# Attention by pairs of token tiles, the maximum pass eight chunks further ahead, and the spectral input laid by columns

## The chip, the cores and the metric

One core of one Trainium2 chip runs the whole program. The metric is the device time in microseconds of one execution, median of the runs shown; a profiled execution gives the trace. Engines are TensorE (PE; its weight loads are PEld), VectorE (DVE), ScalarE (ACT), GpSimd (POOL) and the DMA queue of SyncE (SP).

## What is computed

Four images of 96 channels by 64 x 64 pixels (`x`, float32) go through four layers. Only the first layer's attention and the input of the third's spectral block are touched:

```
k, v, q   = kv_w @ norm(x), kv_w @ norm(x), q_w @ mean_2x2(norm(x))     # 3 heads of 32 channels
A[h]      = softmax over the 4096 tokens of (k[h]^T q[h] * 32**-0.5)    # 4096 x 1024 a head
out[h]    = v[h] @ A[h]                                                  # then spread back and projected
x         = x + proj(out) + depthwise_5x5(v)
...
h         = relu(bn(W1 @ norm(x)))            # 192 channels, then a DFT along the 4096 tokens,
                                              # a diagonal complex product, and back
```

## The kernel before

A loop over the four images runs eight phases one after the other. Each is a block in which every engine has its own queue of instructions, in the order in which they are written, and semaphores tie the queues together: group norm, attention (`attention_phase`), distribution, group norm, convolution, norm and FFN (`norm_ffn_phase` with `layer2`), spectral block (`spectral_phase`), norm and FFN. A phase ends before the next begins.

**Attention, early part.** VectorE normalises eight pieces of 512 columns into x_normed (L609). TensorE projects them in `groups` (`project`, L340): eight k pieces, two q pieces (which need the pooled image), eight v pieces (laid out for the 5 x 5 filter), and eight t groups, the tokens-by-channels v, four matmuls each (L360). Keys and queries are kept as two float16 parts; ScalarE writes the high one (`high`), VectorE the rest (`rest`), and SyncE stacks them with DMAs (L417, L423) so that one matmul of 96 rows makes a float32-like product.

The softmax takes its maximum over all tokens first. For each head and each of eight tiles of 128 queries (`MT`), TensorE makes the scores against eight chunks of 512 tokens (`max_product`, L452): 64 products a head, 192 in all, k = 0 to 191. Of each eight, VectorE reduces chunks 0, 3 and 6 from PSUM (L575); ScalarE copies the other five to float16 (L523), and VectorE folds them (`fold`: one step of two halves L582, two more L584, a reduction L585). The eighth fold of a head is followed by `close_max` (L590). 68 of the products stand between the projections (`early`), in four PSUM banks; from the 65th on a product uses bank 6 or 7 and waits for the reader of product k-2.

When a head's maxima are there, TensorE turns them into a row (`turn_row`, L478), and ScalarE copies the row under the query stack (`row`, L527): as a 97th row of the matmul it subtracts the maximum.

**Loop over token tiles.** 3 heads of 32 tiles of 128 tokens, T = 0 to 95. For tile T TensorE makes the scores (two matmuls of 512, L499), then half a weighing of the pair before (four float32 matmuls of 512 columns into 32 output rows each, two for v and two for the sums of the softmax, L466), then two products of the maximum pass (`beside`), for T = 0 to 61. ScalarE takes the exponent of a tile (L544) and copies chunks; VectorE reduces chunks, folds a group of eight at its end, and fills up with pieces of the depthwise filter (`filter_piece`, L268, the first four at L267), 84 an image. At a head's end `turn_row` stands behind the last tile's scores, and `close_sums` (L532 on ScalarE, L605 on VectorE) takes the accumulators out before the next head's first weighing.

**FFN and spectral block.** The FFN of layer 2 has a second set of jobs ("after"): the result is normalised again, turned by TensorE (L1118) and copied by ScalarE into x_normed as pixels in order (`lay`, L1207), eight copies of 512 columns. The spectral phase reads x_normed as a matmul's weights: `lift` (L1437) takes for each q of 32 the 128 pixels i*32+q, through the view `xt`, against 192 columns of W1, 32 matmuls an image, two passes each. Its results go into the first DFT (`first`, L1449).

## Time and profile before

| | us |
|---|---|
| median of 3 runs (2567.49 to 2574.01) | 2568.77 |
| the profiled execution, time | 2567.86 |
| the profiled execution, span from the first to the last instruction | 2566.6 |
| VectorE begins to normalise in the four images, at | 63.4, 697.8, 1322.0, 1946.3 |
| in the first image: first maximum product | 82.9 |
| row of head 0, 1, 2 copied, at | 132.5, 208.0, 281.4 |
| last sums taken out | 334.3 |
| first `lift` of the spectral phase | 524.7 |

The times from the third line down are from the timeline. An image takes 624 to 634 us; the attention phase is some 270 of them. The granted TensorE clock has a mean of 0.878 of full speed over the span; 0.5 is 1.2 GHz and 1.0 is 2.4 GHz. In a timeline a line may merge several instructions (x4), and its second number is the time from the first's start to the last's end; a matmul's duration holds its way through the array, so that matmuls that follow each other overlap.

### The profile page before, as it was taken

The page shows a single profiled execution, that of the slowest core. Times are in us where ns is not written, and L with a number is a line of the kernel's source. Part 1 is how long each engine was busy: PE and PEld are TensorE (multiplying, and loading weights), DVE is VectorE, ACT ScalarE, POOL GpSimd, SP SyncE. Part 2 cuts the span into 40 slices and gives each one's busy share as a digit, 9 for nine tenths or more (in the row PEclk, how much of TensorE's full clock was granted, in tenths as well). Part 3 has the DMA queues.
Part 4 walks back from the last instruction along what each step waited for, and adds up shares of the span by engine and source line. Part 5 has one row for each costly group of instructions (what it writes and reads, how often), then busy time and mean ns, then how long its engine had stood idle before and what let it go on. Part 6 is the DMA issues. An engine that isn't in the chain of part 4 may idle for free. (4 is left out here: it accounts for less than half of the span.)

```text
span 2566.6 us, 33305 instructions
## 1 busy us (share of the span) xinstructions
PE 2125.8 (83%) x12104; PEld 1191.4 (46%) x12104; DVE 1758.8 (69%) x2880; ACT 1340.8 (52%) x2632; POOL 163.2 (6%) x201
## 2 busy tenths in 40 slices
PE   0988978899689896889868889798986889779896
PEld 0422155589332214559824222566872321356795
DVE  3778975645668888475476888837647789865556
ACT  0577642535467763254446775425554677434464
POOL 1000010200100001030010000111001000011101
PEclk9789978888779998889876999798987799889887
DMA  5300000000130000000021000000013000000001
GB/s 160 71 1 1 1 1 1 1 1 1 51 71 1 1 1 1 1 1 1 26 58 39 1 1 1 1 1 1 1 32 91 1 1 1 1 1 1 1 1 50
DMA packets 14662, 43.24 MB, mean 17 GB/s; under 512 B 4950, under 2 KB 6583, under 8 KB 13848
## 3 DMA queue, kind: packets, MB, share of 16 engines
q1 hardware_dynamic: 14492, 41.01, 6.1%
q8 instruction: 102, 1.67, 0.3%
q14 instruction: 68, 0.56, 0.1%
HBM read 22.91 MB, written 6.29 MB: 11 GB/s over the span
## 5 line engine op out<-in xcount | busy, mean ns | idle before, releaser
L268 DVE SCALAR_TENSOR_TENSOR arena<-arena,lepew 96x1024 f32<-96x1024 f32 x384 | 475.0, 1273 | 0.0
L544 ACT ACTIVATE arena<-ps 128x1024 f32<-128x1024 f32 x384 | 392.5, 1022 | 73.5 <-PE ps L499 69.9
L466 PE MATMUL ps<-arena 128*32 128x512 f32 x1536 | 410.8, 615 | 1.9 <-DVE arena L605 1.5
L466 PE MATMUL ps<-arena,ones 128*32 128x512 f32 x1536 | 410.7, 615 | 0.0
L523 ACT ACTIVATE arena<-ps 128x512 f16<-128x512 f32 x480 | 277.8, 597 | 161.7 <-PE ps L452 161.3
L452 PE MATMUL ps<-arena,query_stack 96*128 96x512 f16 x768 | 271.1, 439 | 70.6 <-DVE partial_max L575 62.5
L575 DVE TENSOR_REDUCE partial_max<-ps 128x1 f32<-128x512 f32 x288 | 196.5, 687 | 164.8 <-PE ps L452 159.4
L499 PE MATMUL ps<-query_stack,arena 97*128 97x512 f16 x768 | 238.1, 392 | 5.6 <-ACT query_stack L527 5.6
L452 PEld LDWEIGHTS ps<-arena,query_stack 96*128 96x128 f16 x768 | 66.2, 107 | 364.5 <-DVE partial_max L575 193.7
L499 PEld LDWEIGHTS ps<-query_stack,arena 97*128 97x128 f16 x768 | 65.8, 100 | 173.9 <-issue 122.0
L1107 PE MATMUL ps<-centering,x_image 96*128 96x96 f32 x768 | 122.0, 312 | 25.7 <-DVE arena L1269 16.9
L1107 PEld LDWEIGHTS ps<-centering,x_image 96*128 96x128 f32 x768 | 116.9, 226 | 56.7 <-DVE arena L1269 39.2
L884 PE MATMUL ps<-arena,conv_high 128*96 128x512 f16 x288 | 117.8, 409 | 26.7 <-DVE arena L963 26.7
L466 PEld LDWEIGHTS ps<-arena 128*32 128x32 f32 x1536 | 56.3, 109 | 170.4 <-issue 110.3
L1337 POOL TENSOR_TENSOR x_image<-x_image,arena 96x512 f32<-96x512 f32 x64 | 75.8, 1187 | 737.9 <-DVE arena L1298 737.9
L1472 PE MATMUL ps<-arena,dft_second 128*128 128x192 f32 (+1 forms) x528 | 122.6, 354 | 0.0
L886 PE MATMUL ps<-arena,conv_low 128*96 128x512 f16 x288 | 116.7, 405 | 0.0
L937 ACT ACTIVATE arena<-ps 128x96 f32<-128x96 f32 x128 | 30.3, 251 | 161.7 <-PE ps L897 161.7
L799 ACT ACTIVATE arena<-arena,row_values 128x102 f32<-128x102 f32 x128 | 47.0, 369 | 122.9 <-DVE row_values L747 122.9
L819 POOL TENSOR_TENSOR arena<-arena,row_values 128x408 f32<-128x408 f32 x32 | 27.7, 867 | 1263.4 <-DVE row_values L754 1263.4
L1223 ACT ACTIVATE arena<-ps 128x1536 f16<-128x1536 f32 x64 | 92.9, 1452 | 21.5 <-PE ps L1142 19.1
L1472 PEld LDWEIGHTS ps<-arena,dft_second 128*128 128x128 f32 (+1 forms) x528 | 96.5, 204 | 12.3 <-issue 8.0
(198 smaller groups left out, 3857.1 us busy)
## 6 DMA issues: line engine op xcount, KB each, us to landing
arena<-arena SPq DMA_DIRECT2D x72, 128.0 KB, 2.3
arena<-in_x SPq DMA_DIRECT2D x20, 384.0 KB, 6.1
x_image<-in_x SPq DMA_DIRECT2D x4, 1536.0 KB, 9.3
out<-x_image SPq DMA_DIRECT2D x16, 384.0 KB, 3.0
dft_second<-in_tf SPq DMA_DIRECT2D x1, 3168.0 KB, 17.6
query_stack<-arena SPq DMA_DIRECT2D x36, 64.0 KB, 2.0
idft_first<-in_ui SPq DMA_DIRECT2D x1, 2112.0 KB, 16.2
arena<-in_ffw SPq DMA_DIRECT2D x4, 144.0 KB
```

What stands on the lines that cost most here:

```text
L268: return dve.scalar_tensor_tensor(out=dst, in0=src, scalar=m.lepew[:, tap:tap + 1], in1=dst, op0=ALU.mult, op1=ALU.add)
L452: pe.matmul(mbank(k), m.qs[0:C, h, mt * 128:(mt + 1) * 128], m.ks[0:C, h, ch * CH:(ch + 1) * CH], start=True, stop=True).then_inc(s["max_m ...
L466: ins = pe.matmul(acc(c, g), w, m.e[:, (2 * r + g % 2) % 4, c * CH:(c + 1) * CH], start=rr == 0, stop=rr == NT // 2 - 1)
L499: ins = pe.matmul(slot(T)[:, c * CH:(c + 1) * CH], m.ks[0:C + 1, h, t * 128:(t + 1) * 128], m.qs[0:C + 1, h, c * CH:(c + 1) * CH], start=T ...
L523: act.activation(m.mx[:, M % 2, i, :], mbank(k), ACT.Copy).then_inc(s["copied"], 1)
L544: act.activation(m.e[:, T % 4, :], slot(T), ACT.Exp).then_inc(s["exped"], 1)
L575: dve.tensor_reduce(m.pmax[:, M, 1 + i:2 + i], mbank(k), AX.X, ALU.max).then_inc(s["reduced"], 1)
L884: pe.matmul(conv_bank(j), m.conv_a[:, tap, :], stack_a[:, r0:r1, 1 + dx:1 + dx + HW], start=tap == 0, stop=False)
L886: pe.matmul(conv_bank(j), m.conv_b[:, tap, :], stack_b[:, r0:r1, 1 + dx:1 + dx + HW], start=False, stop=False)
L1107: ins = pe.matmul(centre_bank(n)[:, r * C:(r + 1) * C], chunk(g)[:, r * 128:(r + 1) * 128], m.center, start=True, stop=True)
L1223: act.activation(up16[g % 2], up_banks, ACT.Copy).then_inc(s["up"], 1)
L1472: ins = pe.matmul(out[:, i * H2:(i + 1) * H2], m.tf[rows, k, i0:i0 + 2 * R], g[t % 3][rows, i * H2:(i + 1) * H2], start=False, stop=i == l ...
```

## The change

Attention. The early projections are reordered to k, four v, q, four v, t, with k pieces in all eight PSUM banks. The maximum pass makes 72 products early, in whole eights, the first behind the last v group and one eight behind each t group. In the eight tiles of head 0, VectorE reduces chunks 0 and 4 and ScalarE copies six; in the others it stays 0, 3, 6 and five. The fold is cut in two: the step of two halves when its copies are there, and the rest (with the reduction) later.

The loop goes by 48 pairs r of tiles: scores of both tiles, two products, the whole weighing of the pair before, two more products, for r = 0 to 29. At the end of a head the row is turned behind the pair's scores, and that pair's four products come behind the weighing. Head 0's row uses banks 2 and 3. ScalarE puts two copies between a pair's exponents. VectorE's order in an even pair is a reduction, the rest of the fold before (and the head's maximum), a reduction, one filter piece; in an odd pair two filter pieces, the halves of the fold, a reduction; without products two filter pieces.

Spectral input. `lay` writes its 16 rows of 32 pixels so that x_normed holds pixel i*32+q at q*128+i, and `xt` reads 128 neighbouring columns.

```diff
-    DVES = (0, 3, 6)
+    LEAD = NCH
+    EARLY = NM + LEAD
+    PER_PAIR = 4
+    def reducers(M):
+        return (0, 4) if M < MT else (0, 3, 6)
...
     def by_dve(k):
-        return k % NCH in DVES
...
     def mbank(k):
-        b = 4 + k % 4 if k < NM else 6 + k % 2
+        b = 4 + k % 4 if k < EARLY else 6 + k % 2
         return m.ps[:, b * CH:(b + 1) * CH]
+    def row_bank(h):
+        b = 2 if h == 0 else 6
+        return m.ps[0:1, b * CH:b * CH + NQ]
     scale = HD ** -0.5
-    kq = [("k", j) for j in range(NCH)] + [("q", j) for j in range(NQ // CH)]
-    groups = kq + [("v", j) for j in range(NCH)] + [("t", j) for j in range(NT // 4)]
+    ks, vs = ([(kind, j) for j in range(NCH)] for kind in "kv")
+    groups = ks + vs[:4] + [("q", j) for j in range(NQ // CH)] + vs[4:] + [("t", j) for j in range(NT // 4)]
+    kq = [g for g, (kind, _) in enumerate(groups) if kind in "kq"]
+    banks = [g if g < 12 else g - 8 if g < 14 else (g - 14) % 4 for g in range(len(groups))]
+    banks[8:12] = range(4)
...
     def project(pe, g):
         kind, j = groups[g]
-        if g >= 4:
-            pe.wait_ge(s["rest"] if g - 4 < len(kq) else s["high"], g - 3)
+        before = [i for i in range(g) if banks[i] == banks[g]]
+        if before:
+            released(pe, before[-1])
         xc = m.xn[0:C, j * CH:(j + 1) * CH]
         if g < NCH:
             pe.wait_ge(s["normed"], g + 1)
-        if g == NCH:
+        if groups[g] == ("q", 0):
...
@@ -390,20 +420,17 @@
     def early(g):
-        first = sum(pairs(q) for q in range(g))
-        return list(range(2 * first, 2 * (first + pairs(g))))
-    def pairs(g):
-        i = g - len(kq) - 3
-        return 0 if i < 0 else 3 - (i % 2 and i > 1)
-    LEAD = 2 * sum(pairs(g) for g in range(len(groups))) - NM
-    def beside(T):
-        k = NM + LEAD + 2 * T
-        return [k, k + 1] if k < HEADS * NM else []
+        i = g - (len(groups) - EARLY // NCH)
+        return range(NCH * i, NCH * (i + 1)) if i >= 0 else ()
+    def beside(r):
+        k = EARLY + PER_PAIR * r
+        return list(range(k, k + PER_PAIR)) if k < HEADS * NM else []
+    PAIRS = TT // 2
+    EXTRA = range(1, 30, 2)
+    PER_HEAD = PAIRS // HEADS
...
-                if k >= NM:
-                    read(pe, k - 2)
-                elif k >= 4:
-                    read(pe, k - 4)
+                if k >= 4:
+                    read(pe, k - (4 if k < EARLY else 2))
...
+            def score(T):
                 h, t = T // NT, T % NT
                 if T >= 2:
                     pe.wait_ge(s["exped"], T - 1)
@@ -499,16 +487,61 @@
                     ins = pe.matmul(slot(T)[:, c * CH:(c + 1) * CH], m.ks[0:C + 1, h, t * 128:(t + 1) * 128],
                                     m.qs[0:C + 1, h, c * CH:(c + 1) * CH], start=True, stop=True)
                 ins.then_inc(s["scored"], 1)
-                if t == NT - 1 and h + 1 < HEADS:
-                    turn_row(h + 1, min(NM + LEAD + 2 * T, HEADS * NM) - 1)
...
+            def weigh(r):
+                h, rr = r // PER_HEAD, r % PER_HEAD
+                pe.wait_ge(s["exped"], 2 * r + 2)
+                for c in range(2):
+                    if rr == 0 and h > 0:
+                        pe.wait_ge(s["summed0"] if c == 0 else s["summed1"], h)
+                    for g in range(4):
+                        t = 2 * rr + g % 2
+                        w = m.vt[:, t, h * HD:(h + 1) * HD] if g < 2 else m.ones[:, 0:32]
+                        ins = pe.matmul(acc(c, g), w, m.e[:, (2 * r + g % 2) % 4, c * CH:(c + 1) * CH],
+                                        start=rr == 0, stop=rr == PER_HEAD - 1)
+                ins.then_inc(s["weighed"], 1)
+            def turn_row(h, last):
+                pe.wait_ge(s["negmax"], h + 1)
+                if h > 0:
+                    read(pe, last - 1)
+                    read(pe, last)
+                for i in range(MT):
+                    ins = pe.transpose(row_bank(h)[:, i * 128:(i + 1) * 128],
+                                       m.nmax[:, h * MT + i:h * MT + i + 1], m.ident)
+                ins.then_inc(s["row_mm"], 1)
+            for g in range(len(groups)):
+                project(pe, g)
+                for k in early(g):
+                    max_product(k)
+            pe.wait_ge(s["high"], len(groups))
+            turn_row(0, EARLY - 1)
+            pe.wait_ge(s["ones"], 16)
+            for h in range(HEADS):
+                pe.wait_ge(s[f"qstack{h}"], 16 * 3)
+            for r in range(PAIRS):
+                h, rr = r // PER_HEAD, r % PER_HEAD
+                last = rr == PER_HEAD - 1 and h + 1 < HEADS
+                score(2 * r)
+                score(2 * r + 1)
+                if last:
+                    turn_row(h + 1, min(EARLY + PER_PAIR * r, HEADS * NM) - 1)
+                if not last:
+                    for k in beside(r)[:2]:
+                        max_product(k)
+                if r > 0:
+                    weigh(r - 1)
+                if last and beside(r):
                     pe.wait_ge(s["row"], h + 2)
-                for k in beside(T):
+                for k in beside(r)[0 if last else 2:]:
                     max_product(k)
-            weigh(TT // 2 - 1, 0)
-            weigh(TT // 2 - 1, 1)
+            weigh(PAIRS - 1)
...
+            def exponent(T):
                 act.wait_ge(s["scored"], T + 1)
                 if T >= 4:
                     act.wait_ge(s["weighed"], (T - 4) // 2 + 1)
                 act.activation(m.e[:, T % 4, :], slot(T), ACT.Exp).then_inc(s["exped"], 1)
-                if t == NT - 1 and h + 1 < HEADS:
+            row(0)
+            for r in range(PAIRS):
+                h, rr = r // PER_HEAD, r % PER_HEAD
+                exponent(2 * r)
+                if rr == PER_HEAD - 1 and h + 1 < HEADS:
                     row(h + 1)
-                if t == 1 and h > 0:
+                else:
+                    for k in beside(r)[:2]:
+                        copy_chunk(k)
+                exponent(2 * r + 1)
+                if rr == 0 and h > 0:
                     close_sums(h - 1)
-                for k in beside(T):
+                for k in beside(r)[0 if rr == PER_HEAD - 1 and h + 1 < HEADS else 2:]:
                     copy_chunk(k)
             close_sums(HEADS - 1)
...
-            def fold(M):
-                n = NCH - dve_has(NCH - 1)
+                M = k // NCH
+                i = reducers(M).index(k % NCH)
+                dve.wait_ge(s["max_mm"], k + 1)
+                dve.tensor_reduce(m.pmax[:, M, 1 + i:2 + i], mbank(k), AX.X, ALU.max).then_inc(s["reduced"], 1)
+            def before(M):
+                return act_has(M * NCH - 1) if M else 0
+            def fold_halves(M):
+                half = copies(M) // 2
                 v = m.mx[:, M % 2, :, :]
-                dve.wait_ge(s["copied"], (M + 1) * n)
-                link(dve.tensor_tensor(v[:, 0:n // 2, :], v[:, 0:n // 2, :], v[:, n // 2:n // 2 * 2, :], ALU.max))
+                dve.wait_ge(s["copied"], before(M) + 2 * half)
+                link(dve.tensor_tensor(v[:, 0:half, :], v[:, 0:half, :], v[:, half:2 * half, :], ALU.max))
+            def fold_rest(M):
...
+            def finish(M):
+                fold_rest(M)
+                if (M + 1) % MT == 0:
+                    close_max(M // MT)
...
-            for g in range(4):
+            for i, g in enumerate(kq):
                 rest(dve, g)
-                if g % 2:
-                    pool_half(dve, link, g // 2, s["pooled"])
-            for g in range(len(groups)):
-                if 4 <= g < len(kq):
-                    rest(dve, g)
-                for k in early(g)[::2]:
-                    max_step(k)
-            for h in range(HEADS):
-                for t in range(NT):
-                    T = h * NT + t
-                    k = (beside(T) or [0])[0]
-                    if t == 1 and h > 0:
-                        close_sums(h - 1)
-                    if k:
-                        max_step(k)
-                        if not beside(T + 1):
-                            fold(HEADS * MT - 1)
-                            close_max(HEADS - 1)
-                    for _ in range(T % 4 != 3 if k else 1 + (T % 8 == 0)):
-                        if done[0] < HERE:
-                            filter_piece()
-            while done[0] < HERE:
-                filter_piece()
+                if i in (1, 3):
+                    pool_half(dve, link, i // 2, s["pooled"])
+            for M in range(EARLY // NCH):
+                mine = [M * NCH + i for i in reducers(M)]
+                reduce_chunk(mine[0])
+                if M > 0:
+                    fold_halves(M - 1)
+                reduce_chunk(mine[1])
+                if M > 0:
+                    finish(M - 1)
+                for k in mine[2:]:
+                    reduce_chunk(k)
+            fold_halves(EARLY // NCH - 1)
+            for r in range(PAIRS):
+                h, rr = r // PER_HEAD, r % PER_HEAD
+                mine = [k for k in beside(r) if by_dve(k)]
+                M = (EARLY + PER_PAIR * r) // NCH
+                if rr == 0 and h > 0:
+                    close_sums(h - 1)
+                if not mine:
+                    if r == (HEADS * NM - EARLY) // PER_PAIR:
+                        finish(HEADS * MT - 1)
+                    filters(2)
+                elif r % 2 == 0:
+                    reduce_chunk(mine[0])
+                    finish(M - 1)
+                    reduce_chunk(mine[1])
+                    filters(1)
+                else:
+                    filters(2 if r in EXTRA else 1)
+                    fold_halves(M)
+                    reduce_chunk(mine[0])
+            filters(HERE)
             close_sums(HEADS - 1)
             dve.wait_ge(s["filtered"], HERE)
     ph.clear()
@@ -1204,7 +1263,10 @@
                     return
                 g = jobs[n][1]
                 act.wait_ge(s["turned"], n + 1)
-                act.activation(m.xn[0:C, g * CH:(g + 1) * CH], turn_bank(n), ACT.Copy).then_inc(s["laid"], 1)
+                rows = CH // LOW
+                by_column = m.xn[0:C, :].rearrange("p (q i) -> p i q", q=LOW)
+                act.activation(by_column[:, rows * g:rows * (g + 1), :],
+                               turn_bank(n).rearrange("p (i q) -> p i q", q=LOW), ACT.Copy).then_inc(s["laid"], 1)
             def leave_down(g):
                 if not 0 <= g < G:
@@ -1383,7 +1445,7 @@
     mixed = [take(W) for _ in range(3)]
     mids = hs
-    xt = m.xn[0:CA, :].rearrange("p (i q) -> p q i", q=PB)
+    xt = m.xn[0:CA, :].rearrange("p (q i) -> p q i", q=PB)
     xq = m.x[:, :].rearrange("p (i q) -> p i q", q=PB)
     z_put = z.rearrange("p (h k a q) -> p h k a q", h=2, k=R, a=2)
```

## Rows read from the trace of the kernel before

**Rows 1.** The page, busy time of each engine over the whole span
```profile
PE 2125.8 (83%) x12104; PEld 1191.4 (46%) x12104; DVE 1758.8 (69%) x2880; ACT 1340.8 (52%) x2632; POOL 163.2 (6%) x201
```

**Rows 2.** Busy time by stretches: from:to, us, engines with instructions, granted clock, DMA
```profile
82.90:132.50 49.60, 44.74 (x148) 23.83 (x148) 35.16 (x60) 29.01 (x54) 0.00 (x0) 0.61 0.31 71
101.00:132.50 31.50, 28.64 (x98) 17.55 (x97) 20.98 (x36) 16.15 (x30) 0.00 (x0) 0.50 0.00 1
716.80:763.30 46.50, 38.17 (x148) 20.40 (x148) 34.77 (x60) 28.46 (x54) 0.00 (x0) 0.74 0.33 76
...
142.00:203.90 61.90, 56.32 (x337) 13.03 (x336) 53.26 (x71) 47.23 (x63) 0.00 (x0) 1.00 0.00 1
203.90:211.00 7.10, 4.56 (x24) 1.34 (x28) 3.91 (x8) 2.67 (x4) 0.00 (x0) 0.76 0.00 0
...
285.00:331.00 46.00, 45.63 (x300) 7.98 (x292) 40.46 (x36) 30.99 (x31) 0.00 (x0) 1.00 0.01 1
```

**Rows 3.** Timeline, one group of eight in the loop: start, us, engine, line, operation
```profile
182.17 1.02 ACT L544 ACTIVATE arena<-ps 128x1024 f32<-128x1024 f32 x1
...
184.97 0.60 PE L452 MATMUL ps<-arena,query_stack 96*128 96x512 f16 x2
...
185.39 0.69 DVE L575 TENSOR_REDUCE partial_max<-ps 128x1 f32<-128x512 f32 x1
...
186.00 0.68 DVE L582 TENSOR_TENSOR arena<-arena 128x1024 f16<-128x1024 f16 x1
...
186.72 0.89 DVE L584 TENSOR_TENSOR arena<-arena 128x512 f16<-128x512 f16 x2
...
188.24 1.27 DVE L268 SCALAR_TENSOR_TENSOR arena<-arena,lepew 96x1024 f32<-96x1024 f32 x1
...
189.43 0.68 DVE L575 TENSOR_REDUCE partial_max<-ps 128x1 f32<-128x512 f32 x1
...
190.16 0.10 PEld L452 LDWEIGHTS ps<-arena,query_stack 96*128 96x128 f16 x1 [1.17 <-DVE partial_max L575]
...
191.09 1.02 ACT L544 ACTIVATE arena<-ps 128x1024 f32<-128x1024 f32 x1
```

**Rows 4.** Timeline, token tiles with no products beside them
```profile
289.51 9.65 DVE L268 SCALAR_TENSOR_TENSOR arena<-arena,lepew 96x1024 f32<-96x1024 f32 x8
...
290.69 0.60 PE L499 MATMUL ps<-query_stack,arena 97*128 97x512 f16 x2
...
291.23 0.62 PE L466 MATMUL ps<-arena 128*32 128x512 f32 x2
...
292.23 0.60 PE L499 MATMUL ps<-query_stack,arena 97*128 97x512 f16 x2
```

**Rows 5.** Timeline, end of the first head
```profile
203.95 1.02 ACT L544 ACTIVATE arena<-ps 128x1024 f32<-128x1024 f32 x1
...
206.44 1.53 PE L478 MATMUL ps<-identity,neg_max 128*1 128x128 f32 x8 [2.59 <-DVE neg_max L590]
...
211.06 1.02 ACT L544 ACTIVATE arena<-ps 128x1024 f32<-128x1024 f32 x1
```

**Rows 6.** Timeline of TensorE, last part before the loop over token tiles
```profile
107.84 1.86 PE L360 MATMUL ps<-wv,x_normed 96*128 96x96 f32 x8
109.49 2.77 PE L452 MATMUL ps<-arena,query_stack 96*128 96x512 f16 x6
...
130.60 1.87 PE L478 MATMUL ps<-identity,neg_max 128*1 128x128 f32 x8 [2.11 <-DVE partial_max L575]
```

**Rows 7.** Groups of instructions, ScalarE's copies: busy us, mean ns, idle before
```profile
L1546 ACT ACTIVATE arena<-ps 96x512 f32<-96x512 f32 x60 | 62.3, 1052 | 1.5 <-PE ps L1484 1.5
...
L1207 ACT ACTIVATE x_normed<-ps 96x512 f32<-96x512 f32 x32 | 18.3, 583 | 2.3 <-PE ps L1118 2.3
```

**Rows 8.** Timeline of TensorE, spectral phase: strided weights, then contiguous ones
```profile
532.25 1.97 PE L1437 MATMUL ps<-w1a,x_normed 97*128 97x192 f32 x8
...
569.86 0.81 PE L1472 MATMUL ps<-arena,dft_second 128*128 128x192 f32 x4
```

78 lines of the change are left out of this document (23 added, 55 removed).

## The prediction

> **What bounds the kernel now.** I read the page first: TensorE is busy 83% of the span, VectorE 69%, ScalarE 52% [rows 1]: no engine is full. The four images repeat one pattern, so I cut one image into stretches. In the early part of attention, from the first product of the maximum pass to the turned row, the granted clock is 0.61 of full in the first image (0.50, the level of 1.2 GHz, throughout its last 31.5 us) and 0.74 in the second; the third and fourth lie between [rows 2]. In the loop over token tiles the clock is at its upper level, 2.4 GHz, TensorE is busy 56.3 of 61.9 us and VectorE 53.3: neither is saturated, so the order of waits decides. After the maximum pass has run out TensorE is busy 45.6 of 46 us and is the bound [rows 2].
>
> The timeline of one group of eight chunks shows the wait. Four exponents take 182.17 to 191.09, 8.92 us. Three follow each other at about 1.97 us, the fourth comes 3.08 us later. VectorE reduces chunk 0 at 185.39, folds the previous group until 188.24, filters, and only at 189.43 reduces chunk 3; the product that needs this bank waits 1.17 us and starts at 190.16 [rows 3]. A group of eight is therefore VectorE's chain closed over TensorE, not TensorE's work.
>
> At the end of a head the exponent after 203.95 comes at 211.06, where 2.23 us is the mean of the loop (8.92/4): 4.9 us are lost, since the transposes of the maximum stand in TensorE's queue behind a fold that ends at 206.44 [rows 5].
>
> **Main loop, groups of eight.** Unit prices, all at full clock. From a product's start to its reduction 0.42 (184.97 to 185.39); reduction to the next linked step 0.61; first fold step 0.72; the remaining fold with its reduction 1.52 (186.72 to 188.24); one filter piece 1.19; from the start of a reduction to the product that needs the bank 0.74 (189.43 to 190.16 and the load) [rows 3]. Scores of one tile and the step to the weighing take 0.54, half a pair's weighing 1.00 [rows 4]. A product is 0.21, a score matmul the same, so the work of a half weighing is 0.85 and its two changes of kind cost 0.11 and 0.14.
>
> The new VectorE order in a group is reduce 0, rest of the fold, reduce 3, three filters, halves of the fold, reduce 6. Chunk 0 of the next group uses the bank of chunk 6 and waits for its reduction, which is last. Counted from the start of product 0: 0.42 to reduce 0. Product 3 comes after product 1 (0.22), the change (0.32), eight weighing matmuls (1.85) and product 2 (0.22), so reduce 3 starts at 2.61+0.42 = 3.03, though VectorE is free at 0.42+0.61+1.52 = 2.55. Then 0.60, three filters 3.57, halves 0.72 and 0.74 to the next product 0: 3.03+0.60+3.57+0.72+0.74 = 8.66 us. TensorE alone would need 2 x (8 x 0.2135 + 1.71 + 0.25) = 7.3, so it idles about 1.3 in front of product 0. The old stall in front of chunk 5 goes; **the reduction of chunk 6 behind three filters is late next.** ScalarE has four exponents and five copies; its copies stand between the exponents, so an exponent can be held by a product, but the second exponent of the held pair ends some 2.2 us after product 0 and is wanted after 3.3: covered. If that cover goes, each tenth adds to the group.
> Before, 62 tiles have products beside them, 15.5 groups; after, 30 pairs, 15 groups: 15.5 x 8.92 = 138.3, 15 x 8.66 = 129.9, **-8.4 us an image**. Bounds: VectorE's durations with no wait, 7.5, gives -26; no gain per group, 8.92, gives -4.5. I take 8.66, the chain.
>
> **Tiles with no products beside them.** A tile takes 1.533 now (290.69 to 292.23) [rows 4]. In pairs the two changes of kind (0.25) come once a pair: 4 x 0.2135 + 1.71 + 0.25 = 2.81 instead of 3.07. Exponents (two of about 0.92 apart) and two filters (2.39) fit below that. 34 x 1.533 = 52.1 against 18 x 2.81 = 50.6: **-1.5**. 81 filter pieces stand in the pairs, 3 more behind: VectorE has done 39 in some 47 us, inside the 50.6, so they cost nothing; without that cover they cost 1.19 each.
>
> **Ends of heads.** The maximum is eight chunks ahead, so the fold that closes a head ends a whole pair earlier and the transposes find it done. They cost their own 1.2 us. But then four products stand in a row behind the row's copy and the second exponent; and the closing of the sums is the first thing on VectorE's queue in the next pair, behind a weighing which itself stands behind product 0. Following that chain, reduce 0 starts at 12.7 where 8.66 is regular, and reduce 3 wins 0.5 back: 3.6 us. The second end has no products: 1.2. Before 4.9 and, as an estimate, half of it: 2.5. **-2.6**. The first pair runs at the low clock (+1.3) and nothing waits for the last group's reduction (-1.3): together 0.
>
> **Early part.** The three projections' stretch up to the query stack hangs on VectorE's normalise, pool and rest, which stay. What moves: all v projections but one run before the products, 72 products instead of 68 come in eights, ScalarE copies six of eight. At the low clock six products take 2.77 with a tail (0.426 each), a t group 1.65 [rows 6]: a group of eight is 5.06, and 8 x 5.06 + 3.4 = 43.9 from the first product to the transposes. Before, that is 47.7 (82.90 to 130.60) in the first image and 44.6 in the second (46.5 to the row, less the 1.9 of the transposes), about 45.9 in the mean [rows 2, 6]. At the full clock VectorE's chain (0.61+1.0+0.60+1.52, a fold step of three halves put at 1.0) with some waits gives 4.0, so 36. With the clock's present mix 41.4. All low is -2.0, the present mix -4.5; I take **-3.3**, the t groups now coming at once being what speaks for the low side. The 2.1 us wait for the maximum in front of the transposes at 130.60 goes [rows 6].
>
> **Spectral input.** Sixty-four loads an image read 128 float32 columns 128 bytes apart: eight matmul passes take 1.97 with a tail of 0.38, 0.227 apart. With contiguous weights of the same size and the same 192 columns, four passes take 0.81, 0.162 apart [rows 8]. 48 of them save 0.06 each at full clock, the first 16 only in the images that start at full clock, about half: -3.4. The price is on ScalarE: eight copies into x_normed take 583 ns now; the nearest strided write from PSUM is the 96x512 copy at 1052 [rows 7]. Three to four of the eight are in the chain that ends the phase: +1.5 (between 0 and +4). Sum **-1.9**, ends -3.4 and +0.6.
> The page "TensorE: Matmul & The Clock Gate", section LDWEIGHTS, of the Trainium skill puts a load at its number of columns and nothing else, which would make the first term nothing and leave the phase 1.5 us longer; the trace disagrees [rows 8], since the same 128 columns keep the passes 0.227 apart strided and 0.162 contiguous. The Trainium skill's "ScalarE: Activation LUTs" (What ACT_TABLE_LOAD costs) gives one element a cycle for every function; by that the strided copies would stay at 583 ns and the sum would be 6 us lower; the row at 1052 ns for the same shape speaks against it [rows 7].
>
> **Sum.** -8.4-1.5-2.6-3.3-1.9 = -17.7 us an image, four images -70.8. The profiled execution took 2567.86 us (its span is 2566.6); minus 70.8 is 2497.1. The median of the runs, 2568.77, is 0.9 above the profiled one, which is less than I can tell; I say 2497.
>
> **The rivals.**
> *TensorE-bound loop.* If reduction 6 isn't what product 0 waits for (shorter filters, or slack in the order that I don't see), a group takes 7.5: 60 groups x 1.16 = 70 less, 2427. Against it: the bank and the queue order are written in the code. 0.08.
> *The clock returns early.* Products in unbroken eights at the low clock leave TensorE without a gap; if it goes back to full, the early part takes 36: another 6.6 us an image, 2471. Against: from 101 to 132.5 it was busy 28.6 of 31.5 us and stayed at 0.50 [rows 2]. 0.15.
> *Gains stay on paper.* The loop's groups stay at 8.9 because ScalarE's copies hold an exponent, and the early part is all low: 2497 + 15 + 5 = 2517, up to 2535 with ends of heads as before. 0.15.
> *The weight load goes by columns alone*, the other side of the spectral term: no gain from contiguous loads, 3.4 an image, 2511. 0.04, since the rows speak against it. It is the rule of the Trainium skill's page on TensorE told above.
> *Slower: the main loop loses the clock.* Where TensorE idles 1.3 us in front of product 0 in one piece, and more at the ends of heads, the granted clock can fall and the group become TensorE's at half speed: 14.7 against 8.66, 6 us each. Above 12 of the 60 groups the kernel is slower than before; with 20 it stands at 2617. For it: at the end of the first head, where TensorE idles over 2 us, the granted clock is 0.76 in a stretch of 7.1 us [rows 2, 5]. Against: the loop holds full clock through its present 1.2 us stalls [rows 2, 3]. 0.05.
> *The forecast case*, 2480 to 2512: 0.53.
>
> **Numbers.** Range 2458 to 2528: it takes in the clock case and most of the paper case, and leaves out the TensorE-bound and the slow one. A measurement tells about 0.3% (8 us) from no change. Faster by more 0.91, within it 0.03, slower 0.06.
>
> **What would show it.** Right: in a group of eight the product of chunk 0 waits for VectorE's reduction about 1.3 us and exponents come four in 8.66; the wait in front of chunk 5 is gone; tiles at the end come at 1.4 each; the transposes wait for no maximum; loads of x_normed take about 190 ns, the copies about 1050. Wrong: groups at 7.5 or 8.9, a granted clock near 1.0 in the early part, low clock stretches inside the loop, or a second exponent that scores wait for.

## The result, and the profile after

The changed kernel takes 2467.6 us (median of 4 runs, 2452.38 to 2485.53), beside 2571.39 us for the kernel before on the same chip. The ratio is 0.960, 95% interval 0.9533 to 0.9667: faster by 104 us in the medians, where 71 were predicted; the prediction's range holds it. All ratios here are over the executions of a kernel that lie within 1.5% of its fastest, which leaves out two runs of one kernel below and one of another; medians are over all. The profiled execution took 2485.53 us, span 2484.2: 82.4 us less than the profiled one of before. The comparison that follows is between these two executions, in mean us of the four images, from the timelines:

| stretch of an image | before | after | | predicted |
|---|---|---|---|---|
| normalise to first product | 19.1 | 20.35 | +1.2 | 0 |
| first product to row copy of head 0 | 47.8 | 38.15 | -9.7 | -3.3 |
| row copy to last sums | 201.8 | 188.2 | -13.6 | -12.5 |
| last sums to first `lift` | 188.75 | 193.0 | +4.25 | +1.5 |
| `lift` phase | 29.6 | 25.1 | -4.5 | -3.4 |
| `lift` to the next image | 138.7 | 140.4 | +1.7 | 0 |

Together -20.6 an image, -82.4 in four. The page's busy line answers to [rows 1]:

```profile
PE 2050.9 (83%) x12104; PEld 1202.6 (48%) x12104; DVE 1745.3 (70%) x2848; ACT 1344.2 (54%) x2664; POOL 162.4 (7%) x201
```

The instructions of TensorE are the same in number, and it is busy 75 us less: part of the gain is clock, part the shorter loads of the spectral block. The windows of the early part, first product to row, of the first, second and fourth image (from:to, us, busy us of PE, PEld, DVE, ACT, POOL, then granted clock, DMA share, GB/s), answer to [rows 2]:

```profile
84.80:120.40 35.60, 28.84 (x144) 14.70 (x144) 31.64 (x53) 30.04 (x62) 0.00 (x0) 0.98 0.43 99
...
688.90:724.50 35.60, 28.80 (x144) 14.66 (x144) 31.64 (x53) 30.06 (x62) 0.00 (x0) 0.98 0.43 99
1898.40:1944.10 45.70, 44.12 (x144) 24.01 (x144) 32.27 (x53) 31.83 (x62) 0.00 (x0) 0.55 0.34 77
```

Three images run it at the upper level of the clock, the fourth at the lower for 41.0 of its 45.7 us. VectorE's busy time is nearly the same in both; 10.1 us lie between them. The timeline of a group of eight in the loop, after, answers to [rows 3] (start, us, engine, line, operation, idle before and its releaser):

```profile
139.71 0.69 DVE L618 TENSOR_REDUCE partial_max<-ps 128x1 f32<-128x512 f32 x1
...
140.46 0.61 PE L477 MATMUL ps<-arena,query_stack 96*128 96x512 f16 x2 [1.14 <-DVE partial_max L618]
140.89 0.69 DVE L618 TENSOR_REDUCE partial_max<-ps 128x1 f32<-128x512 f32 x1 [0.48 <-PE ps L477]
...
141.50 0.88 DVE L636 TENSOR_TENSOR arena<-arena 128x512 f16<-128x512 f16 x2
...
142.41 0.69 DVE L637 TENSOR_REDUCE partial_max<-arena 128x1 f32<-128x512 f16 x1
...
143.50 0.69 DVE L618 TENSOR_REDUCE partial_max<-ps 128x1 f32<-128x512 f32 x1 [0.40 <-PE ps L477]
...
144.11 3.66 DVE L268 SCALAR_TENSOR_TENSOR arena<-arena,lepew 96x1024 f32<-96x1024 f32 x3
...
147.69 0.68 DVE L628 TENSOR_TENSOR arena<-arena 128x1024 f16<-128x1024 f16 x1
148.41 0.69 DVE L618 TENSOR_REDUCE partial_max<-ps 128x1 f32<-128x512 f32 x1
...
149.16 0.61 PE L477 MATMUL ps<-arena,query_stack 96*128 96x512 f16 x2 [1.14 <-DVE partial_max L618]
```

From product to product 140.46 to 149.16, 8.70 us. VectorE's order is the predicted one: reduction of chunk 0, rest of the fold, reduction of chunk 3, three filter taps, halves of the fold, and at 148.41 the reduction of chunk 6, for which TensorE stands idle 1.14 us. The end of the first head (answering to [rows 5]) and two pairs without products ([rows 4]), same timeline:

```profile
187.81 1.03 PE L515 MATMUL ps<-identity,neg_max 128*1 128x128 f32 x8
...
188.88 1.01 ACT L560 ACTIVATE query_stack<-ps 1x1024 f16<-1x1024 f32 x1 [0.45 <-PE ps L515]
...
264.07 1.04 PE L487 MATMUL ps<-query_stack,arena 97*128 97x512 f16 x4
...
266.90 1.04 PE L487 MATMUL ps<-query_stack,arena 97*128 97x512 f16 x4
```

The transposes wait for no maximum, where they waited 2.59 us; a pair without products takes 2.83. Of the spectral phase, the groups of the loads and of the copies (busy us, mean ns, idle before), then the timeline, answer to [rows 7, 8]. The first line is that of the strided loads before:

```profile
L1437 PEld LDWEIGHTS ps<-w1a,x_normed 97*128 97x128 f32 x256 | 61.0, 313 | 4.6 <-issue 4.6
...
L1499 PEld LDWEIGHTS ps<-w1a,x_normed 97*128 97x128 f32 x256 | 43.0, 198 | 7.3 <-issue 6.5 <-ACT arena L1626 0.7
...
L1268 ACT ACTIVATE x_normed<-ps 96x512 f32<-96x512 f32 x32 | 31.9, 1036 | 0.3 <-PE ps L1177 0.3
```

```profile
513.20 1.47 PE L1499 MATMUL ps<-w1a,x_normed 97*128 97x192 f32 x8
```

Eight passes take 1.47 instead of 1.97 us. And the stretch from the last sums to the first `lift`, in which the change touches only the copies, in the third and fourth image:

```profile
1516.70:1711.80 195.10, 156.61 (x858) 110.52 (x859) 128.42 (x239) 79.04 (x227) 28.95 (x36) 0.82 0.00 1
2133.20:2321.70 188.50, 147.66 (x859) 104.18 (x859) 128.43 (x239) 79.09 (x227) 28.86 (x36) 0.86 0.00 1
```

The same work of VectorE and ScalarE, 6.6 us apart, with TensorE busy 9 us more at the lower mean clock. This is where part of the gain was given back.

### The profile page after: what moved, and what is told of

Its sections match the earlier page's. It is cut to its first block and busy times, and to the rows that moved or that the text cites. A ratio compares the mean times of both kernels' runs of the same rounds, so it can differ in the third digit from the quotient of the medians.

```text
span 2484.2 us, 33369 instructions
## 1 busy us (share of the span) xinstructions
PE 2050.9 (83%) x12104; PEld 1202.6 (48%) x12104; DVE 1745.3 (70%) x2848; ACT 1344.2 (54%) x2664; POOL 162.4 (7%) x201
## 5 line engine op out<-in xcount | busy, mean ns | idle before, releaser
L268 DVE SCALAR_TENSOR_TENSOR arena<-arena,lepew 96x1024 f32<-96x1024 f32 x384 | 466.6, 1274 | 0.0
L575 ACT ACTIVATE arena<-ps 128x1024 f32<-128x1024 f32 x384 | 386.3, 1024 | 58.6 <-PE ps L487 55.5
L503 PE MATMUL ps<-arena 128*32 128x512 f32 x1536 | 368.9, 602 | 0.0
L503 PE MATMUL ps<-arena,ones 128*32 128x512 f32 x1536 | 368.8, 602 | 0.0
L556 ACT ACTIVATE arena<-ps 128x512 f16<-128x512 f32 x512 | 281.6, 603 | 140.4 <-PE ps L477 133.3
L477 PE MATMUL ps<-arena,query_stack 96*128 96x512 f16 x768 | 247.7, 412 | 88.4 <-DVE partial_max L618 77.6
L618 DVE TENSOR_REDUCE partial_max<-ps 128x1 f32<-128x512 f32 x256 | 176.7, 690 | 103.2 <-PE ps L477 100.4
L487 PE MATMUL ps<-query_stack,arena 97*128 97x512 f16 x768 | 204.9, 390 | 4.8 <-ACT query_stack L560 4.8
L503 PEld LDWEIGHTS ps<-arena 128*32 128x32 f32 x1536 | 73.1, 109 | 194.6 <-issue 187.0
L1188 PE MATMUL ps<-arena,w2q 128*96 128x512 fp8e5 x192 | 70.1, 485 | 41.5 <-DVE arena L1351 41.5
```

The source lines that it names most:

```text
L268: return dve.scalar_tensor_tensor(out=dst, in0=src, scalar=m.lepew[:, tap:tap + 1], in1=dst, op0=ALU.mult, op1=ALU.add)
L477: pe.matmul(mbank(k), m.qs[0:C, h, mt * 128:(mt + 1) * 128], m.ks[0:C, h, ch * CH:(ch + 1) * CH], start=True, stop=True).then_inc(s["max_m ...
L487: ins = pe.matmul(slot(T)[:, c * CH:(c + 1) * CH], m.ks[0:C + 1, h, t * 128:(t + 1) * 128], m.qs[0:C + 1, h, c * CH:(c + 1) * CH], start=T ...
L503: ins = pe.matmul(acc(c, g), w, m.e[:, (2 * r + g % 2) % 4, c * CH:(c + 1) * CH], start=rr == 0, stop=rr == PER_HEAD - 1)
L556: act.activation(m.mx[:, M % 2, i, :], mbank(k), ACT.Copy).then_inc(s["copied"], 1)
L575: act.activation(m.e[:, T % 4, :], slot(T), ACT.Exp).then_inc(s["exped"], 1)
```

## The experiments

The theory at the outset: the loop is VectorE's chain closed over the bank of chunk 6; and the clock of the early part is decided by something at or before its first product, not by its length. The rivals stand with each run. "First product to row" is always the early part as in the table. The runs were made in sets on several chips, each with the kernel before beside it (medians 2566.72 to 2577.51 us), so kernels of two sets compare better by their ratios than by their medians.

**The two halves of the change apart.** The kernel before with the spectral edit alone:

```diff
-                act.activation(m.xn[0:C, g * CH:(g + 1) * CH], turn_bank(n), ACT.Copy)...
+                act.activation(by_column[:, rows * g:rows * (g + 1), :], ..., ACT.Copy)...
...
-    xt = m.xn[0:CA, :].rearrange("p (i q) -> p q i", q=PB)
+    xt = m.xn[0:CA, :].rearrange("p (q i) -> p q i", q=PB)
```

> The kernel before with the spectral edit alone (columns laid by the copy, contiguous loads). Theory: the lift phase loses 3.8 us in an image that starts at full clock and the slow copies give back about 1.5, so 2.4 us an image, some 10 us, 2561. Rival (a load costs by its columns alone): nothing in the lift, the copies' price remains, 2575 or more. Loads of x_normed about 190 ns instead of 313, the copies about 1050 ns instead of 583.

Measured 2551.44 us, ratio 0.9897 (0.9829 to 0.9965). Three of four `lift` phases take 24.6 us, as in the changed kernel. The median fell by 26 us, where the shorter loads less the slower copies make some 3 us an image, 12 in all; the rest must lie in parts without an edit, and no trace places it.

The changed kernel with that edit undone:

> The changed kernel with the spectral edit undone. Theory: the attention edit has nearly the whole gain; about 10 us slower than the changed kernel, 2470 to 2490 by how many images keep the full clock in the early part. Rival: the two halves share the gain, then over 2500.

Measured 2494.6 us, ratio 0.9682 (0.9627 to 0.9737), just above what was expected. 0.9897 x 0.9682 is 0.958: the halves add up to the change, attention some three quarters by these medians. In its profiled execution three images of the early part are at the lower clock and the fourth at the upper, the other way round than in the changed kernel, with the same code there (the first and the fourth):

```profile
83.10:129.60 46.50, 45.00 (x144) 24.28 (x144) 32.27 (x53) 31.81 (x62) 0.00 (x0) 0.52 0.33 76
1924.60:1959.80 35.20, 28.48 (x144) 14.52 (x144) 31.62 (x53) 30.02 (x61) 0.00 (x0) 0.99 0.43 101
```

**Balance of reductions in the early part.** VectorE takes chunks 0, 3 and 6 in head 0's tiles too, as it did before:

```diff
-        return (0, 4) if M < MT else (0, 3, 6)
+        return (0, 3, 6)
```

> The changed kernel with VectorE reducing chunks 0, 3 and 6 in head 0 too, so that ScalarE copies five instead of six: the split of the work undone, the order of projections and products kept. By VectorE's chain an early group of eight takes 0.61+0.72+0.60+1.52+0.60 = 4.05 plus the tail of waits, about 4.9 at full clock instead of 3.95. Theory (density keeps the clock): TensorE is then busy under half of the time, the granted clock falls to 0.50 with the t groups in every image as in the kernel before, and the early part, first product to row, takes about 46 us in all four images: 2500. Rival (the unbroken eights keep it): the clock stays at 1.00 and the part takes about 42: 2485 to 2490.

Measured 2435.77 us, ratio 0.9487 (0.9422 to 0.9552): not slower. The clock stayed up in all images but for 10 us in the third, and an early part takes 36.7 us instead of 35.6:

```profile
83.40:120.10 36.70, 28.46 (x144) 13.39 (x144) 34.31 (x61) 28.84 (x54) 0.00 (x0) 1.00 0.42 96
```

Neither expectation held: 42 and 46 us were both too long. The share of work between the two engines is worth 1 us an image, and the new share isn't needed for the upper level. In the third image the clock falls at 2.2 us behind the first product and is back at 12.5, while TensorE is at work throughout:

```profile
1273.50:1283.80 10.30, 10.30 (x35) 5.86 (x34) 7.45 (x13) 6.96 (x14) 0.00 (x0) 0.50 0.83 190
```

**The chain of the loop.** One filter tap of the odd pairs is put behind the reduction of chunk 6:

```diff
                 else:
-                    filters(2 if r in EXTRA else 1)
+                    filters(1)
                     fold_halves(M)
                     reduce_chunk(mine[0])
+                    filters(1)
```

> The changed kernel with one of the two filter pieces of an odd pair moved behind the reduction of chunk 6. Theory (product 0 of the next eight waits for that reduction, behind three filters): the reduction comes 1.19 us earlier, VectorE has no wait left in the group and its own chain, 0.61+1.52+0.60+3.57+0.72+0.60 = 7.6 to 7.7 us, is the group in place of 8.69: 60 groups x 1.0 = 60 us less, 2405 to 2415. Rival (the order of ScalarE's copies and exponents, or TensorE's own 7.34, holds the group): 8.2 or more, under 30 us.

Measured 2427.91 us, ratio 0.9402 (0.9336 to 0.9468). The timeline of VectorE's part of a group:

```profile
149.99 0.68 DVE L628 TENSOR_TENSOR arena<-arena 128x1024 f16<-128x1024 f16 x1
...
150.71 0.69 DVE L618 TENSOR_REDUCE partial_max<-ps 128x1 f32<-128x512 f32 x1
...
151.32 1.27 DVE L268 SCALAR_TENSOR_TENSOR arena<-arena,lepew 96x1024 f32<-96x1024 f32 x1
151.45 0.11 PEld L477 LDWEIGHTS ps<-arena,query_stack 96*128 96x128 f16 x2 [0.55 <-DVE partial_max L618]
...
157.60 0.68 DVE L628 TENSOR_TENSOR arena<-arena 128x1024 f16<-128x1024 f16 x1
```

And the busy time of one group:

```profile
149.99:157.60 7.61, 7.55 (x50) 2.14 (x50) 7.51 (x11) 6.54 (x10) 0.00 (x0) 1.00 0.01 2
```

149.99 to 157.60 is 7.61 us a group, with VectorE at work without a wait, and row copy to last sums takes 175.5 to 176.1 us, 12 less than after. The same VectorE work, one tap moved: the chain over chunk 6's bank was the bound, as the prediction said. The time falls by 40 us in the medians, to above the expected 2405 to 2415, where the loop gives 49; in its profiled execution the early part is partly or all low in all four images.

**What decides the clock of the early part.** In the changed kernel TensorE is idle in front of its first product, waiting for the query stack. Its row in the second and in the fourth image:

```profile
688.92 1.04 PE L477 MATMUL ps<-arena,query_stack 96*128 96x512 f16 x4 [1.16 <-DMA query_stack<-arena]
```

```profile
1898.37 0.82 PE L477 MATMUL ps<-arena,query_stack 96*128 96x512 f16 x3 [1.16 <-DMA query_stack<-arena]
```

The same wait, then 35.6 us in the one and 45.7 in the other. I took the wait away by work with no effect on the result: the last v projection is issued three times.

```diff
-            ins = pe.matmul(pbank(g), m.wv[:, :], xc, start=True, stop=True)
+            for _ in range(1 + 2 * (j == NCH - 1)):
+                ins = pe.matmul(pbank(g), m.wv[:, :], xc, start=True, stop=True)
```

> The changed kernel with the last v projection made three times over in the same bank (same values), so that TensorE works through the wait for the query stack, which is 1.2 to 1.5 us of idle time in front of the first product. Theory (that gap is what lets the clock fall, after which the mix of products and t groups never raises it): full clock in the early part in all four images and in all timed runs, 35.6 us from first product to row each, 2450 with little spread. Rival (the gap does not decide, the clock's phase against the stretch does): some images still low for about 41 us, runs scattered over 2450 to 2490.

Measured 2437.93 us, ratio 0.9496 (0.9466 to 0.9526). TensorE's timeline has no wait ahead of the products, and all four images are at the upper level up to their last 3 us (the first and the last shown):

```profile
81.48 2.31 PE L388 MATMUL ps<-x_normed,wv 96*96 96x512 f32 x5
83.70 2.66 PE L478 MATMUL ps<-arena,query_stack 96*128 96x512 f16 x8
```

```profile
83.70:119.40 35.70, 29.00 (x145) 14.73 (x144) 31.63 (x53) 30.54 (x62) 0.00 (x0) 0.96 0.43 99
...
1877.90:1913.50 35.60, 28.83 (x145) 14.67 (x143) 31.63 (x53) 30.50 (x63) 0.00 (x0) 0.98 0.42 98
```

Next, the q projections ahead of all v, which was meant to bring the first product forward (the projections then take four PSUM banks in turn):

```diff
-    groups = ks + vs[:4] + [("q", j) for j in range(NQ // CH)] + vs[4:] + ...
+    groups = ks + [("q", j) for j in range(NQ // CH)] + vs + ...
```

> The changed kernel with the two q projections put back in front of the v projections (banks by turns of four). Theory (the four v projections in front of them hold the query stack up): the first product comes 19.0 to 19.5 us after the first normalise instead of 20.4 to 21.1 at full clock, 1 to 1.5 us an image, about 5 us in all, below what the clock's scatter lets the median tell. Rival (the DMA of the stack sets it): no change of that distance.

Measured 2440.13 us, ratio 0.9523 (0.9493 to 0.9553). The first product didn't come forward: it starts 20.3 us behind the first normalise in the first image and 23.5 in the others, since the wait now lies ahead of the q projections and the eight v projections fill TensorE up to the first product. Both views of that distance fell. But the wait just ahead of the first product is gone here too, and the clock is up in the early part of all four images. In the last three it falls at the earlier wait, of 1.9 to 2.0 us, and is back 5.3 us ahead of the first product:

```profile
83.40:119.20 35.80, 28.96 (x145) 14.71 (x143) 31.63 (x53) 30.55 (x63) 0.00 (x0) 0.97 0.42 96
```

The other direction: the first product also waits for the second head's stacks.

```diff
                     pe.wait_ge(s[f"kstack{h}0"], 16 * 3)
+                if k == 0:
+                    pe.wait_ge(s["qstack1"], 16 * 3)
+                    pe.wait_ge(s["kstack10"], 16 * 3)
```

> The changed kernel with the first max product waiting for the second head's stacks too (queries and the first half of its keys), so that the idle time ahead of it grows from about 1.5 us to 3 us or more. Theory (a gap there lets the clock fall): the early part is at the low level in all four images, first product to row 44 to 46 us, the time 2485 to 2505 us. Rival (the clock's fall there depends on something else, and the gap's length does not matter): images at the full clock remain, 35.6 us each plus the gap, and the time stays at 2455 to 2480 us.

Measured 2496.1 us, ratio 0.9704 (0.9618 to 0.9791): 28 us slower than the changed kernel in the medians, of which some 15 are the longer wait itself. The wait is 5.4 to 5.9 us, and no image begins its early part at the upper level; the first is low throughout, the third is back at the upper level after 28.7 us and the fourth after 18.5, against the expectation of four low images:

```profile
87.83 1.44 PE L480 MATMUL ps<-arena,query_stack 96*128 96x512 f16 x3 [5.86 <-DMA arena<-arena]
```

```profile
87.80:135.00 47.20, 45.97 (x144) 24.61 (x144) 32.27 (x53) 31.89 (x61) 0.00 (x0) 0.50 0.26 60
1920.50:1961.00 40.50, 35.83 (x144) 18.70 (x144) 31.90 (x53) 30.89 (x61) 0.00 (x0) 0.75 0.31 70
```

Does the wait ahead of the first product explain the old kernel too? There the v projection ahead of its first product is issued three times (the edit of the tripled projection, with `j == 3` in place of the last).

> The kernel before, with the v projection that stands ahead of its first max product issued three times (the same values into the same bank), so that TensorE is not idle before that product. Theory (idle time just ahead of the first product is what lets the clock fall, whatever the order of the work): the early part of the kernel before stays at the full clock until its t groups at least; its low-clock time falls from 24 to 38 us per image to under 15, first product to row goes from 47 to 40 us or less, and the time is 2540 us or less. Rival (the idle time that the row and the t groups bring in the old order is enough by itself): low-clock time stays over 20 us per image, and the time within 10 us of the kernel before.

Measured 2575.04 us, ratio 1.0008 (0.9968 to 1.0047). The rival held in the time, and in the low stretches all but held: two images have 18.6 and 19.3 us low, where it asked for over 20. The early part of the first image, in two windows, and TensorE's waits up to the fall:

```profile
84.60:100.00 15.40, 11.99 (x48) 4.84 (x46) 13.37 (x24) 12.75 (x25) 0.00 (x0) 1.00 0.85 196
100.00:132.80 32.80, 29.77 (x101) 18.59 (x101) 21.59 (x38) 16.41 (x31) 0.00 (x0) 0.50 0.06 15
```

```profile
91.63 0.82 PE L453 MATMUL ps<-arena,query_stack 96*128 96x512 f16 x3 [1.32 <-DVE partial_max L576]
...
95.86 1.47 PE L453 MATMUL ps<-arena,query_stack 96*128 96x512 f16 x5 [0.61 <-DVE partial_max L576]
...
100.08 0.61 PE L453 MATMUL ps<-arena,query_stack 96*128 96x512 f16 x1 [1.25 <-DVE partial_max L576]
```

The clock now holds past the first products, and falls at 100.0, behind waits of 1.32, 0.61 and 1.25 us among the products. In the other three images it falls 16 to 26 us behind the first product, in two of them only after two more waits of 1.15 and 1.08 us; 18.6 to 32.7 us an image are low, beside 24.1 to 38.3 in the kernel before. Two images of the kernel before, the third and the fourth, behave alike with their first wait of 1.49 us in place: they fall 16.0 and 16.4 us behind the first product, behind the same three waits. At the full clock the new order has no wait longer than 0.62 us before the one ahead of its transposes (the changed kernel, first image):

```profile
116.82 0.39 PE L477 MATMUL ps<-arena,query_stack 96*128 96x512 f16 x1 [0.62 <-DVE partial_max L618]
118.64 1.28 PE L515 MATMUL ps<-identity,neg_max 128*1 128x128 f32 x6 [1.43 <-DVE neg_max L643]
```

So the old order loses the clock of the early part with or without the first wait, in four images of four; the new order can keep it. That is the clock gain of the change. That the waits among the products make the old order fall is read from these rows; no run took them away one by one. The Trainium skill's "TensorE: Matmul & The Clock Gate" (A second HAM failure mode: psum-queue depth-cycling) says that frequent short idle times between groups of matmuls make the clock fall and return, with no long wait for a DMA; these three rows agree.

**The copies of the spectral input.** The loads stay contiguous, and the copies write whole rows (the pixels then stand in another order):

```diff
-                act.activation(by_column[:, rows * g:rows * (g + 1), :], ..., ACT.Copy)
+                act.activation(m.xn[0:C, g * CH:(g + 1) * CH], turn_bank(n), ACT.Copy)
```

> The changed kernel with the copies into x_normed writing in rows again while the loads still read neighbouring columns; the spectral phase thus works on pixels in another order and its output is another, the amount of work is the same. Theory: the copies go from 1040 back to 583 ns and the end of the FFN phase comes 1.5 us an image sooner, 6 us in all. Rival (ScalarE has slack there): the copies shorten but the distance from the last copy's job to the first load does not change by more than 0.5 us.

Measured 2478.93 us, ratio 0.9664 (0.9632 to 0.9695), of which the untouched early part took its share. In place of the total I read the end of the phase: from the fifth copy to the first load 3.43 us instead of 4.11 (in all four images, but for one of the changed kernel). The group of the copies, mean 583 ns as before:

```profile
L1266 ACT ACTIVATE x_normed<-ps 96x512 f32<-96x512 f32 x32 | 18.3, 583 | 2.3 <-PE ps L1177 2.3
```

Strided copies cost 0.68 us an image, 1.1 in the third image of the changed kernel, which is at the lower clock there. This lies between the two expectations of 1.5 and of at most 0.5.

**Together.** Filter tap moved and projection tripled:

> Both edits that have each brought something, together: the filter taps behind the second part of the fold's reduction in odd pairs, and the last v projection issued three times so that TensorE does not stand idle ahead of the first max product. If the two gains are independent (theory), first product to row measures 35.6 us in all four images as with the projection tripled alone, first row to sums 175 to 176 us as with the filter moved alone, and the time is 2385 to 2400 us. Rival: the shorter loop leaves the clock's state elsewhere so that the early part falls back to 44 us or more in some images; then 2405 to 2430 us.

Measured 2423.16 us, ratio 0.9419 (0.9347 to 0.9491). Both local expectations came true (35.7 to 35.8 and 176.0 to 176.6 us in every image), the total did not. Its second image between last sums and `lift` shows why:

```profile
877.50:1072.50 195.00, 156.58 (x858) 110.50 (x858) 128.41 (x239) 79.04 (x227) 28.95 (x36) 0.82 0.00 1
```

Three images of four have 195.0 to 195.1 us there and 136 to 141 behind the `lift`, where the run with the q projections first has 188.4 to 188.6 in all four and 126 to 131. Those up to 16 us an image have no edit in them. I had reckoned from the median of the filter run, whose untouched parts were short, and not from its rows.

The same with three reducers early:

> As e8, with chunks 0, 3 and 6 reduced by VectorE in the early part too (11 ScalarE copies per two tiles become 10). Theory: at the full clock this balance is worth 1 us per image or nothing, as VectorE's and ScalarE's shares in the early part are nearly even: within 6 us of e8. Rival: VectorE becomes the limit of the early part, which then takes 37 us or more: 5 to 10 us slower than e8.

Measured 2407.9 us, the median of four runs; the ratio 0.929 (0.9205 to 0.9375) is that of the two shortest, 2381.55 and 2396.38 us, and by the median it would be 0.937. The early parts take 36.7 to 37.2 us. The intervals of this run and the one before overlap, so that it is no slower is all that stands.

Last, the version the runs point to, with no repeated work: q first, tap moved, three reducers.

> The version that the runs point to, without repeated work: the q projections ahead of all v projections (no idle time of TensorE just ahead of the first product, as in e6), the filter taps behind the second part of the reduction in odd pairs (as in e4), chunks 0, 3 and 6 on VectorE throughout (as in e3). Independent gains (theory): first product to row 36 to 37 us with less than 5 us low in all images, first row to sums 175 to 176 us, and the windows between 188 and 195 us as in the other runs; from e6's 2440 less 4 x 12 us of loop: 2385 to 2405 us. Rival (the later first product and the shorter loop shift the low stretches into the spectral part and the windows): 2405 to 2430 us, with both parts untouched by the edits at their longer durations (195 and 141 us).

Measured 2421.51 us (6 runs, 2398.04 to 2423.72), ratio 0.9381 (0.9343 to 0.942). The early part is at the upper level in all images up to its last 3 us, the loop at 175.9 to 176.6 us; between last sums and `lift` three images of four take 193.6 to 194.4 us. The rival's total held.

```profile
679.20:716.00 36.80, 28.48 (x145) 13.37 (x143) 34.35 (x61) 29.32 (x55) 0.00 (x0) 1.00 0.40 93
```

It is 6% faster than the kernel before and, by the intervals, faster than the changed kernel. It isn't shown to be faster than the moved tap alone (0.9402, 0.9336 to 0.9468). Of its three edits only the moved tap is shown to gain by itself in a part that repeats to about 1 us.

## Why the prediction was right, and where it was not

*The whole.* The forecast was -17.7 us an image and the profiled execution has -20.6, and so near a total is partly luck. The terms of the early part, of row to sums and of the `lift` phase were together 8.6 us too small; 5.7 us came back in the later first product and in stretches without an edit, for which the sum had almost nothing. Which level the early part has differs from image to image, at 10 us each, and the changed kernel with the spectral edit undone drew three low images where the changed kernel drew one.

*Main loop.* Right, term by term: 8.69 to 8.70 us a group for 8.66, TensorE's idle time 1.14 for 1.3, caused by the instruction named as late next. With the tap moved a group takes 7.61, VectorE's own work without a wait, for which the prediction's bound was 7.5. TensorE alone, 7.3, was not reached by either kernel, so the TensorE-bound rival was wrong.

*Tiles without products.* Right: 2.83 for 2.81 a pair.

*Ends of heads.* Direction right, size -4.5 instead of -2.6 (the stretch's -13.6 less -7.9 for the groups and -1.2 for the pairs). The transposes wait no more; the end of the second head cost more before than the half of the first that I gave it. From exponent 60 to 68 the timeline has 17.6 us before, of which two tiles with products and six without are 13.7: 3.9, not 2.5. The remaining 0.5 isn't placed.

*Early part.* The step that failed. The sum took -3.3, between all low and the present mix; measured -9.7. The duration at the low clock was right, 43.9 to the transposes (44.6) and 45.8 to the row (45.7). That at the full clock, 36, was also one to the transposes, which start at 33.8 there and the row's copy at 35.6, so it was 2.2 too long; this makes 1.6 of the 6.4 us missing. The larger part is which of the two holds: one image of four is low, where the -3.3 amounts to more than three. The argument "busy 28.6 of 31.5 us and stayed at 0.50" came from a stretch already low; it shows that the low level can last under work, which the fourth image repeats (busy 44.12 of 45.70, 0.55). It says nothing of what makes the clock fall. The rival "the clock returns early" had 2471 at 0.15; the median is 2467.6. Its time came true, its mechanism only in part: in the three images at the upper level the clock doesn't return, it doesn't fall. In the fourth it does return, after 41.0 us, too late to gain.

*A step left out.* The first product is 1.2 us later; I had put this stretch at no change. In the new order the q projections stand behind four v projections, and eight v projections stand ahead of the first product instead of four. With q first it came no earlier, so which of the two sets the delay stays open.

*Spectral input.* Loads 198 ns for about 190, copies 1036 for about 1050. The passes brought -3.8 an image at the same full clock (28.4 to 24.6) for -3.4; the copies cost 0.68 for 1.5, perhaps since TensorE's transposes cover part of their chain. Net about -3 for -1.9. Both rules of the Trainium skill weighed there fail by these rows. By "TensorE: Matmul & The Clock Gate" (LDWEIGHTS) a load goes by its column count alone; 128 columns took 313 and 198 ns. By "ScalarE: Activation LUTs" (What ACT_TABLE_LOAD costs) every ACTIVATE takes one element a cycle; the strided copies did not stay at 583 ns.

*Slower by a lost clock in the loop.* Didn't happen: the loop is at the low level for 8.7 to 10.2 us an image, 12.7 to 13.5 before. In the changed kernel all of it lies behind the row of head 0, where before 3.4 us also lay at the end of the first head; 1.14 us of idle time a group doesn't bring the clock down.

*Untouched parts.* The sum had nothing for them. They took back 6 us an image in the profiled execution, of which 0.7 are the copies. The profiled execution is the slowest of the four runs, so 82 us is less than the 104 of the medians; in which stretch the other runs are shorter no trace shows.

## What to carry to other kernels

Where the instruction that another engine waits for stands behind movable work on its own engine, put that work behind it: one filter tap moved was worth 12 us an image, more than any fine balance. Price a stretch at both levels of TensorE's clock, then ask what idle time of TensorE precedes and interrupts it, for a stretch that is low shows only that low can last. With parts that shift by up to 16 us an image with no edit in them, judge an edit by its own stretch, and build a sum from rows of one execution, never from another kernel's median.

## What was not expected of the hardware

Counted over the profiled executions in the new order, image by image: with no idle time just ahead of the first product the early part began at the upper level and stayed there, up to its last 3.3 us, in 20 images of 20 (five kernels); with 1.2 to 1.6 us of it in 9 of 20 (five kernels); with 5.4 us or more in none of 4. By kernel the 9 are 3 of the changed one, 1 with attention alone, 3 with three reducers early, none with the tap moved, 2 with the copies in rows. In the other 11 the clock falls 2.1 to 2.4 us behind the first product; in six of them it is back within the early part, after 10.2 to 41.0 us of work that is the same as where it lasts to the end. Equal waits of 1.16 us had both outcomes in one execution; what separates them isn't settled. Two of the five kernels without the wait had q first, so order and wait are not apart there; the other three had the repeated projection, one of them nothing else. The stretch from the last sums to the first `lift` takes from 187 to 195 us in the new order for the same instructions, at a granted clock from 0.89 to 0.82, and neither the early part's clock nor its length foretells which. The Trainium skill's "TensorE: Matmul & The Clock Gate" (What's actually happening) has the monitor run by its own time, not from the kernel's start, and two images with equal code that differ agree with that; none of these runs shows it directly.

A float32 weight load of 128 columns 128 bytes apart took 313 ns, of neighbouring ones 198; ScalarE's write with elements 512 bytes apart 1036 ns instead of 583. The Trainium skill's "SBUF — State Buffer" (Specifications (TRN2)) says that each crossing to a new line of the memory costs time; both rows agree in direction.
